# Attention kernel: the softmax division moves from the probabilities to each head's output projection, added to x head by head

### What does this kernel compute?

```python
q = rms_norm((x @ wq).reshape(B, L, 16, 128), q_norm_w)      # B = 4, L = 256, 16 heads, 4 key/value heads
k, v = (x @ wk), (x @ wv)                                     # own keys and values
k_ctx, v_ctx = (h_ctx_kv @ wk_ctx), (h_ctx_kv @ wv_ctx)       # 256 context keys and values
# rope on q and k; keys = context, then own (causal); each kv head serves 4 q heads
scores = einsum('blhd,bmhd->bhlm', q, k_full) * scale + mask
probs = softmax(scores, axis=-1)
out = einsum('bhlm,bmhd->blhd', probs, v_full).reshape(B, L, 2048)
x = x + out @ wo
```

### What does the change do?

The probabilities stay unnormalized: `divide` on ACT is gone, and the transposes wait for exp itself. The row sums of all eight units of a group are kept (two groups deep), and one reciprocal per group takes them all. `project_out` now works head by head: both row tiles of one head go to bank 7, and two `scalar_tensor_tensor` on DVE multiply them by the head's reciprocal row sums and add them to x. The next head's matmuls wait until those adds have read the bank. On PE the four heads of a group are projected in steps 3, 5 and 7 of the next group and step 1 of the one after; on DVE their adds stand in steps 4 and 6 of the next group and 0 and 2 of the one after. V_lo moves from step 3 to step 2.

```diff
-                at_least(act, s["probs_ready"], u - 1)
+                at_least(act, s["rtotal_done"], g - 1)
                 act.activation(probs[:, slot, 0:keys], banks[slot][:, 0:keys], ACT.Exp, ...
-                               accum_out=total[:, slot:slot + 1]).then_inc(s["exp_done"], 1)
-            def divide(g, b, n):
-                act.wait_ge(s["rtotal_done"], u + 1)
-                act.activation(probs[:, slot, 0:keys], probs[:, slot, 0:keys], ACT.Copy,
-                               scale=rtotal[:, slot:slot + 1]).then_inc(s["probs_ready"], 1)
+                               accum_out=total[:, g % 2, n:n + 1]).then_inc(s["exp_done"], 1)
...
             def turn_p(g, n):
-                pe.wait_ge(s["probs_ready"], u + 1)
+                pe.wait_ge(s["exp_done"], u + 1)
...
-            def project_out(g, kv, j, half):
+            def project_out(g, kv, h):
+                if h % 2 == 0:
+                    pe.wait_ge(s["oT_hi"], g * 2 + h // 2 + 1)
+                    pe.wait_ge(s["oT_lo"], g * 2 + h // 2 + 1)
                     pe.wait_ge(s["wo_lo"], kv + 1)
+                at_least(pe, s["out_added"], (g * REP + h) * 2)
+                for j in range(2):
                     ins = product(pe, banks[7][:, j * D:j * D + D], both(OT, ALL, h, slice(j * P, j * P + P)),
-                                  both(wo, ALL, slice(h * D, h * D + D)), j == 0 and h == 0, h == REP - 1,
-                                  shared=True)
+                                  both(wo, ALL, slice(h * D, h * D + D)))
+                ins.then_inc(s["out_done"], 1)
...
                 if n == 0:
-                    if lies(g - 2):
-                        project_out(g - 2, None, 1, 1)
+                if n == 1 and lies(g - 2):
+                    project_out(g - 2, None, 3)
                 if n == 3 and lies(g - 1):
-                    project_out(g - 1, before, 0, 0)
-                if n == 4 and lies(g - 1):
-                    project_out(g - 1, before, 1, 0)
+                    project_out(g - 1, before, 0)
+                if n == 5 and lies(g - 1):
+                    project_out(g - 1, before, 1)
                 if n == 7 and lies(g - 1):
-                    project_out(g - 1, before, 0, 1)
+                    project_out(g - 1, before, 2)
...
-            def row_sum(g, b, n):
-                v.reciprocal(rtotal[:, slot:slot + 1], total[:, slot:slot + 1]).then_inc(s["rtotal_done"], 1)
-            def add_out(g, b):
-                v.tensor_tensor(x[:, at, :], banks[7][:].rearrange("p (j d) -> p j d", j=2), x[:, at, :],
-                                ALU.add).then_inc(s["out_added"], 1)
+            def row_sums(g):
+                v.wait_ge(s["exp_done"], (g + 1) * UNITS)
+                v.reciprocal(rtotal[:, g % 2], total[:, g % 2]).then_inc(s["rtotal_done"], 1)
+            def add_out(g, b, h):
+                v.wait_ge(s["out_done"], g * REP + h + 1)
+                for j in range(2):
+                    t, n = 2 * (b % B) + j, 2 * h + j
+                    v.scalar_tensor_tensor(x[:, t, :], banks[7][:, j * D:j * D + D], rtotal[:, g % 2, n:n + 1],
+                                           x[:, t, :], ALU.mult, ALU.add).then_inc(s["out_added"], 1)
...
+                if n == 1 and lies(g - 1):
+                    row_sums(g - 1)
+                if n in (0, 2) and lies(g - 2):
+                    add_out(g - 2, b - 2, 2 + n // 2)
+                if n in (4, 6) and lies(g - 1):
+                    add_out(g - 1, b - 1, (n - 4) // 2)
                 if n == 2:
                     if lies(g + 1):
                         add_rope(g + 1, b + 1, 1)
+                        v_lo(g + 1, b + 1, 0)
+                        v_lo(g + 1, b + 1, 1)
-                if n == 3 and lies(g + 1):
-                    v_lo(g + 1, b + 1, 0)
-                    v_lo(g + 1, b + 1, 1)
```

More of the change, by code:

```diff
@@ L875, in attention @@
         bias = sb("exp_bias", [P, 2], F32)
-        total = sb("exp_total", [P, 2], F32)
-        rtotal = sb("exp_rtotal", [P, 2], F32)
+        total = sb("exp_total", [P, 2, UNITS], F32)
+        rtotal = sb("exp_rtotal", [P, 2, UNITS], F32)
         probs = sb("probs", [P, 2, KEYS], F32)
@@ L893, in attention @@
             qk_turned qkT_hi qkT_lo v_hi v_lo scores_ready negmax_done bias_ready exp_done rtotal_done
-            probs_ready p_turned pT_hi pT_lo pv_done oT_hi oT_lo out_half_done out_done out_added"""
+            p_turned pT_hi pT_lo pv_done oT_hi oT_lo out_done out_added"""
         s = {n: sem("c_" + n) for n in names.split()}
@@ L987, in split_wo_hi @@
                 act.wait_ge(s["wo_loaded"], kv * 16 + 16)
-                at_least(act, s["out_done"], kv * B)
+                at_least(act, s["out_done"], kv * B * REP)
                 act.activation(wo[0][:], raw_o[:], ACT.Copy).then_inc(s["wo_hi"], 1)
@@ L1017, in oT_hi @@
                 act.wait_ge(s["pv_done"], g * 2 + half + 1)
-                at_least(act, s["out_done"] if half else s["out_half_done"], g)
+                at_least(act, s["out_done"], (g - 1) * REP + 2 * half + 2)
                 act.activation(OT[0][:, 2 * half:2 * half + 2, :], banks[6][:].rearrange("p (h n) -> p h n", h=2),
@@ L1032, in exp @@
                 at_least(act, s["p_turned"], u - 1)
-                at_least(act, s["probs_ready"], u - 1)
+                at_least(act, s["rtotal_done"], g - 1)
                 act.activation(probs[:, slot, 0:keys], banks[slot][:, 0:keys], ACT.Exp,
                                bias=bias[:, slot:slot + 1], scale=r[:, b % 4, n % 2, n // 2:n // 2 + 1],
-                               accum_out=total[:, slot:slot + 1]).then_inc(s["exp_done"], 1)
-            def divide(g, b, n):
-                u, slot, keys = g * UNITS + n, n % 2, keys_of(n % 2)
-                act.wait_ge(s["rtotal_done"], u + 1)
-                act.activation(probs[:, slot, 0:keys], probs[:, slot, 0:keys], ACT.Copy,
-                               scale=rtotal[:, slot:slot + 1]).then_inc(s["probs_ready"], 1)
+                               accum_out=total[:, g % 2, n:n + 1]).then_inc(s["exp_done"], 1)
             def pT_hi(g, n):
@@ L1061, in _ @@
             exp(0, 0, 0)
-            divide(0, 0, 0)
             def step(g, b, n, kv):
@@ L1089, in step @@
                         split_hi(kv + 1, 0)
-                ahead(divide, g, b, n + 1)
                 if lies(g):
@@ L1174, in values @@
                     ins.then_inc(s["pv_done"], 1)
-            def project_out(g, kv, j, half):
-                if half == 0 and j == 0:
-                    pe.wait_ge(s["oT_hi"], g * 2 + 1)
-                    pe.wait_ge(s["oT_lo"], g * 2 + 1)
+            def project_out(g, kv, h):
+                if h % 2 == 0:
+                    pe.wait_ge(s["oT_hi"], g * 2 + h // 2 + 1)
+                    pe.wait_ge(s["oT_lo"], g * 2 + h // 2 + 1)
                     pe.wait_ge(s["wo_lo"], kv + 1)
[L1183 to L1187, removed]
+                at_least(pe, s["out_added"], (g * REP + h) * 2)
+                for j in range(2):
                     ins = product(pe, banks[7][:, j * D:j * D + D], both(OT, ALL, h, slice(j * P, j * P + P)),
-                                  both(wo, ALL, slice(h * D, h * D + D)), j == 0 and h == 0, h == REP - 1,
-                                  shared=True)
-                if j == 1:
-                    ins.then_inc(s["out_done"] if half else s["out_half_done"], 1)
+                                  both(wo, ALL, slice(h * D, h * D + D)))
+                ins.then_inc(s["out_done"], 1)
             wait_weights(0)
@@ L1321, in pT_lo @@
                                 f32(PT[0][at]), ALU.subtract).then_inc(s["pT_lo"], 1)
-            def row_sum(g, b, n):
-                u, slot = g * UNITS + n, n % 2
-                v.wait_ge(s["exp_done"], u + 1)
-                at_least(v, s["probs_ready"], u - 1)
-                v.reciprocal(rtotal[:, slot:slot + 1], total[:, slot:slot + 1]).then_inc(s["rtotal_done"], 1)
-            def add_out(g, b):
-                v.wait_ge(s["out_done"], g + 1)
-                at_least(v, s["out_added"], g)
-                at = slice(2 * (b % B), 2 * (b % B) + 2)
-                v.tensor_tensor(x[:, at, :], banks[7][:].rearrange("p (j d) -> p j d", j=2), x[:, at, :],
-                                ALU.add).then_inc(s["out_added"], 1)
+            def row_sums(g):
+                v.wait_ge(s["exp_done"], (g + 1) * UNITS)
+                at_least(v, s["out_added"], (g - 1) * REP * 2)
+                v.reciprocal(rtotal[:, g % 2], total[:, g % 2]).then_inc(s["rtotal_done"], 1)
+            def add_out(g, b, h):
+                v.wait_ge(s["out_done"], g * REP + h + 1)
+                v.wait_ge(s["rtotal_done"], g + 1)
+                at_least(v, s["out_added"], (g * REP + h) * 2)
+                for j in range(2):
+                    t, n = 2 * (b % B) + j, 2 * h + j
```

(17 more changed lines are left out.)

### What did one profiled run look like?

How to read it: one execution, slowest core, us unless ns; L and a number is a source line. 1 busy time by engine, 2 the same in 40 slices (tenths; PEclk the granted TensorE clock), 3 DMA queues, 4 the chain that set the end, 5 groups by cost and what they waited for, 6 DMA issues and landing times. The chain is left out here.

```text
span 916.0 us, 16006 instructions
## 1 busy us (share of the span) xinstructions
PE 823.3 (90%) x5183; PEld 704.9 (77%) x5183; DVE 683.0 (75%) x1456; ACT 564.7 (62%) x1207; POOL 350.1 (38%) x404
## 2 busy tenths in 40 slices
PE   4898999999758899998999999999884899999995
PEld 3776788888646678877777777777672799999995
DVE  5775888888876777777777777777776488888882
ACT  2113332222237898888888888888872287777772
POOL 2100122223253554465455545554210334444322
PEclk9998999999788999999999999999997599999998
DMA  6001011110100010000100100000005578798831
GB/s 219 1 1 34 19 52 52 52 34 18 47 1 1 24 47 1 1 5 21 47 1 1 41 1 2 1 1 1 1 24 206 169 214 228 185 257 224 223 70 24
DMA packets 24249, 58.38 MB, mean 64 GB/s; under 512 B 5160, under 2 KB 11696, under 8 KB 23664
## 3 DMA queue, kind: packets, MB, share of 16 engines
q1 hardware_dynamic: 18128, 48.56, 16.4%
q0 software_dynamic: 5760, 7.87, 5.4%
q10 hardware_dynamic: 288, 1.05, 0.4%
HBM read 51.43 MB, written 6.03 MB: 63 GB/s over the span
## 5 line engine op out<-in xcount | busy, mean ns | idle before, releaser
L1320 DVE TENSOR_TENSOR PT_lo<-bank,PT_hi 128x384 fp32r<-128x384 f32 (+1 forms) x128 | 79.4, 620 | 60.1 <-ACT PT_hi L1048 60.1
L1041 ACT ACTIVATE probs<-probs,exp_rtotal 128x384 f32<-128x384 f32 (+1 forms) x128 | 85.9, 671 | 42.1 <-DVE exp_rtotal L1327 42.1
L1034 ACT ACTIVATE probs<-bank,exp_bias,r 128x384 f32<-128x384 f32 (+1 forms) x128 | 92.9, 725 | 4.3
L1313 DVE TENSOR_REDUCE negmax<-bank 128x1 f32<-128x384 f32 (+1 forms) x128 | 78.8, 616 | 14.0 <-PE bank L1148 12.3
L1593 POOL DMA_INDIRECT out_x<-d_y_rows,d_scatter_index x30 | 50.8, 1693 | 92.6 <-DVE d_y_rows L1808 88.1
L948 POOL TENSOR_TENSOR squares<-q_rows 128x512 f32<-128x512 f32 x32 | 33.8, 1058 | 119.5 <-ACT kv_rows L999 118.3
L1789 DVE TENSOR_TENSOR d_w_lo<-d_w_raw,d_w_hi 128x1024 fp32r<-128x1024 f32 x60 | 73.3, 1225 | 7.5 <-ACT d_w_hi L1622 6.9
L1157 PE MATMUL bank<-ident,probs 128*128 128x128 f32 x448 | 71.5, 277 | 6.8 <-ACT probs L1041 6.5
L957 POOL TENSOR_TENSOR r<-means,c_minus_half 128x6 f32<-128x6 f32 x32 | 46.0, 1437 | 76.4 <-DVE means L1277 76.4
L88 PE MATMUL bank<-d_hT_of_slot_hi,d_w_lo 128*128 128x256 f32 x240 | 69.7, 290 | 2.7 <-DVE d_hT_of_slot_lo L1799 2.7
L1048 ACT ACTIVATE PT_hi<-bank 128x384 fp32r<-128x384 f32 (+1 forms) x128 | 69.0, 539 | 1.5 <-PE bank L1157 1.4
(11 more groups left out here) (270 smaller groups left out, 2830.6 us busy)
## 6 DMA issues: line engine op xcount, KB each, us to landing
d_w_raw<-in_wd SPq DMA_DIRECT2D x60, 512.0 KB, 4.8
b_w_raw<-in_wb SPq DMA_DIRECT2D x17, 384.0 KB, 3.1
c_w_raw<-in_wqkv SPq DMA_DIRECT2D x4, 1024.0 KB, 4.9
c_wo_raw<-in_wo SPq DMA_DIRECT2D x4, 512.0 KB, 3.8
ctxT_raw<-in_ctxT ACTq DMA_DIRECT2D x2, 512.0 KB, 6.9
x<-in_x SPq DMA_DIRECT2D x2, 512.0 KB, 7.0
h_rows<-h SPq DMA_DIRECT2D x2, 512.0 KB, 6.2
out_x<-x SPq DMA_DIRECT2D x1, 1024.0 KB, 7.7
```

The lines of the kernel that those rows point to most:

```text
L1034: act.activation(probs[:, slot, 0:keys], banks[slot][:, 0:keys], ACT.Exp, bias=bias[:, slot:slot + 1], scale=r[:, b % 4, n % 2, n // 2:n / ...
L1041: act.activation(probs[:, slot, 0:keys], probs[:, slot, 0:keys], ACT.Copy, scale=rtotal[:, slot:slot + 1]).then_inc(s["probs_ready"], 1)
L1313: v.tensor_reduce(negmax[:, slot:slot + 1], banks[slot][:, 0:keys], AX_X, ALU.max, negate=True).then_inc(s["negmax_done"], 1)
L1320: v.tensor_tensor(PT[1][at], banks[2 + j][:, 0:kt * P].rearrange("p (k n) -> p k n", k=kt), f32(PT[0][at]), ALU.subtract).then_inc(s["pT_l ...
```

### What were the times without the change?

| what | value |
|---|---|
| median of 3 runs | 916.46 us |
| profiled execution / its span | 917.82 us / 916.0 us |
| busy over the span: PE, DVE, ACT, POOL | 823.3, 683.0, 564.7, 350.1 us |
| 560 to 600 us: PE, DVE, ACT busy, granted clock | 39.07, 30.08, 33.63 of 40 us, 1.00 |
| 520 to 560 us: PE, DVE, ACT busy, granted clock | 35.99, 29.85, 32.87 of 40 us, 1.00 |
| mean of one (380 to 690 us): PT_hi L1048, PT_lo L1320, row maximum L1313, OT_lo L1305 | 539, 620, 617, 691 ns |
| PE spacing of output matmuls (128x256) around 573 us | about 0.12 us |

### What was predicted before the run?

The prediction took TensorE to set the pace in the attention stretch. 24 us of returned waits, less 16 us of new waits and 1 us of tail, plus a little hidden, made about 8 us faster: 908 us, range 896 to 921 us.

### What happened to the run time?

Change in run time: +0.33%.

The changed kernel takes 918.88 us, the kernel before 916.44 us in the same rounds: ratio 1.0033 (95% interval 1.0021 to 1.0046), slower by about a third of a per cent. ScalarE lost its 86 us of division, and TensorE still is no busier.

A forecast was written before the change was run, and what follows sets the result against it.

The forecast's parts named there:

- TensorE bounds the stretch: Between 380 and 690 us TensorE is busy 289.8 of 310 us, so relieving other engines returns about 20 us at most.
- its matmul work stays the same: On TensorE the change leaves 24 output matmuls for each group.
- VectorE gains about 1.9 us of work per group: VectorE loses eight reciprocals and one add, gains eight scaled adds of about 476 ns; it can carry this on average.
- taking the division off ScalarE frees TensorE: Removing 128 divide passes, 85.9 us of ScalarE, returns some 24 us of TensorE's waits.
- the listed waits and their like: Most of TensorE's 18.8 us of waits between 380 and 690 us, with the same kind in groups outside: some 24 us.
- such hidden stalls: Short TensorE stalls beneath matmul latency, returned as "a little hidden" on top of the 24 us.
- a new wait of about 1 us per group: In step 1 the last head's matmuls wait for the previous head's bank-7 adds, late on VectorE: 16 us in all.
- the hand-over costs 16 us in the groups and 1 us in the tail: Bank-7 waits of about 1 us per group, 16 us in all; the last group's tail grows by about 1 us.
- VectorE, the fullest engine beside TensorE, could make it slower: VectorE makes every new bank-7 wait last, two of them 1.4 us per group, 45 us; chance of slower 0.20.
- 925 us for this case: Slower case: 45 us of bank-7 waits against 24 us returned, with hidden gains near 925 us.
- The likeliest case: Whole kernel about 8 us faster, 908 us; chance of faster 0.70.

### Why was the prediction wrong?

The main cause: the change earned 37 us and paid about 39 us for the way in which it passes one PSUM bank from head to head. With the division left out and the four heads still summed in the bank the kernel took 880.22 us against 917.20 us; with separate heads, the change as it is, it took 918.88 us, 38.7 us more. (The net loss in the same rounds is 2.4 us; the two times come from different rounds, between which the kernel before moved by 0.8 us.) Moving one pair of adds to the front of VectorE's step 0, with the same work, brought 894.65 us; with four banks for the last group's heads as well, it was 889.35 us.

- That TensorE bounds the stretch, and that its matmul work stays the same: right. It was busy 245 of 260 us before, 244 after, and 257 where neither the division nor the hand-over was there.
- That VectorE gains about 1.9 us of work per group: right. It was busy 683.0 us before and 711.3 us after, 1.8 us more for each of 16 groups.
- That taking the division off ScalarE frees TensorE: right in kind, too small in size. The prediction put it at 24 us, the listed waits and their like. The run with the division out and the heads summed gained 37 us. A regular group fell from 25.55 to 23.88 us, 1.67 us, where the list shows about 0.9 us of waits per group (0.37 for exp, 0.27 for OT_lo, 0.29 for kT_lo); the groups around a weight split fell by more, from 27.5 and 26.7 to 24.2 us. A gap in the records is shorter than the stall, as a matmul's record goes on for some 0.16 us after the next could have started (0.28 us long at a spacing of 0.12 us). For three gaps that is about 0.5 us, an estimate; the remaining quarter of a microsecond was not traced. The prediction named such hidden stalls and gave them next to nothing.
- That a new wait of about 1 us per group would arise in step 1, because the third head's adds come behind PT_lo, the row maximum and OT_lo: right to the mechanism, and nearly to the number, 0.95 us seen in each regular group. With the adds first, the wait went and 24 us with it.
- That the hand-over costs 16 us in the groups and 1 us in the tail: this is the step that failed. It priced the wait of the ordinary group alone. In the three groups in which VectorE splits weights in step 0, the adds come behind the split too: the wait is 2.5 us, and behind it the granted clock is 0.53 to 0.61 for some 4 us. Such a group takes 28.75 us, against 25.6 for the others of that kernel, 27.5 before the change, and 24.7 with the adds moved to the front. The tail lost 7.2 us, not 1: of four heads in a row three wait about 1 us for the adds of the last, and the clock is at 0.50 from there on. With four banks for the last group alone the stretch from the last PV matmul to the next layer's first row-token matmul went from 29.41 to 22.43 us, and the kernel to 913.67 us. How much of the tail is the clock's is open: with the division kept and the heads apart the same waits left the clock at 1.00, and that stretch took 24.04 us.
- A third term may be the order on TensorE. Moving the matmuls from steps 0 and 4 to 1 and 5, behind the scores, lets TensorE reach those scores before exp is done: the 0.18 us waits for exp, still there with the adds moved (24.42 us per group against 23.88), are absent with summed heads. That this order is their cause is read from the timeline and was not tried by itself.
- That VectorE, the fullest engine beside TensorE, could make it slower: its load alone, added to the kernel with summed heads as reductions that nobody waits for, cost 10.7 us of the 38.7. The two edits that remove the waits, with VectorE's work unchanged, gave back 29.5 us. Whether the 9 us then left are VectorE's load or TensorE's order is not shown. The prediction's 925 us for this case does not come out of its terms either: 916 + 45 - 24 is 937, so it counts 12 us of hidden gains where the forecast counts about 1.

The likeliest case was named as 8 us faster, a small difference of two larger terms. Both were too small, the cost by the larger factor: 38.7 for 17 against 37 for 24. That the measured time lies within 11 us of the forecast is luck: the two errors offset each other.

### What carries over to other kernels?

When a sum leaves PSUM for a read after each part, the accumulator bank becomes a single buffer between two engines: follow in the order of both programs where the reader reaches the read and where the writer comes back, in the ordinary step, in the step with extra work, and in the drained tail, where nothing covered the wait here. Put the read that frees a buffer ahead of work that others don't wait for, best into idle time that the reader has there already. Treat listed waits of a pipelined engine as a lower bound, on both sides of the sum, and a forecast that is the small difference of two such terms as open in its sign.

### What did the runs show of the hardware?

- A gap of 2.52 us on TensorE in an otherwise full stretch was followed by a granted clock of 0.53 and 0.61 in the next two stretches of 2 us; a 128x512 matmul took 0.63 us there instead of 0.39. Gaps of 0.95 us in each group left it at 1.00. In the tail of the changed kernel it fell to 0.50 amid gaps of about 1 us around 0.7 us of matmuls; with the division kept, gaps of 0.84 to 0.94 us in the same place left it at 1.00. What decides between the two is not shown.
- The router stage's time went with the clock: from the last add to x to the first row-token matmul it took 20.26 us at 0.50 (changed kernel), 18.00 us with the clock at 0.50 for some 3 us from about 696 us on and again from 703 us (kernel before), and 16.96 us with 1.00 up to 700 us (last group in four banks).
- A VectorE instruction with two SBUF operands, 0.42 us in the median, took up to 1.54 us beside GpSimd's tensor operations; one with a PSUM operand or a reduction of one SBUF operand kept its time to within 16 or 25 ns.
- What the separate heads cost depends on what stands beside them: 13 us with the division, 38.7 us without it. That their waits partly take the place of the division's is read from the lists of waits.
